# A transformer stack on one core: expert stages in blocks of 128 rows instead of 256, with a ring of four layer-1 banks and the layer-1 bias folded into the weights

**Profile.** The page is one execution under the profiler, slowest core; times in us unless marked ns, Lnnn a source line. Parts: engine busy times, 40 slices in busy tenths (PEclk is TensorE's granted clock), DMA queues, the critical chain, the costliest instruction groups (busy, mean ns, idle before and its releaser), DMA issues.

```text
span 1018.5 us, 21447 instructions
## 1 busy us (share of the span) xinstructions
PE 808.7 (79%) x6792; PEld 489.1 (48%) x6792; DVE 608.9 (60%) x2062; ACT 443.2 (44%) x762; POOL 529.0 (52%) x678
## 2 busy tenths in 40 slices
PE   3489998989898989888699937888888868699900
PEld 1133333333333333335289924667777745399900
DVE  2467777676777776647544423676887747454411
ACT  0166566666666565652044413443444312144400
POOL 6165656565656556344265234576765433455064
PEclk9999899898999999898989977997999959899955
DMA  9200000000000000004023410000000002123323
GB/s 281 85 2 1 0 0 0 0 0 0 0 0 0 0 0 0 2 1 133 17 68 73 60 47 13 12 14 8 11 8 1 2 0 84 31 75 70 63 82 88
DMA packets 41433, 33.90 MB, mean 33 GB/s; under 512 B 5056, under 2 KB 36176, under 8 KB 41376
## 3 DMA queue, kind: packets, MB, share of 16 engines
q1 hardware_dynamic: 36384, 22.90, 7.8%
q0 software_dynamic: 4992, 10.23, 4.7%
HBM read 20.80 MB, written 12.32 MB: 33 GB/s over the span
## 4 chain that ended last, share of the span: by engine, by line
PE 54%; DVE 21%; issue 10%; POOL 9%; ACT 3%; DMA 2%; DVEq 1%; SPq 1%; POOLq 0%
PE PS L1409 8%; PE PS L1394 4%; DVE masked L1669 4%; POOL work L789 4%; PE PS L1402 3%; PE PS L524 2%; PE PS L1418 2%; PE PS L1438 2%; PE PS L525 2%; PE PS L868 2%; PE PS L526 2%; PE PS L527 2%; PE PS L545 2%; PE PS L547 2%; PE PS L546 2%
## 5 line engine op out<-in xcount | busy, mean ns | idle before, releaser
L1669 DVE CUSTOM_DVE_ANT_0 masked<-PS,later 128x384 f32<-128x384 f32 (+3 forms) x512 | 236.7, 489 | 112.1 <-PE PS L1394 106.7
L1581 ACT ACTIVATE PR<-PS 128x1024 f32<-128x1024 f32 (+3 forms) x256 | 178.3, 709 | 108.0 <-PE PS L1402 106.5
L1394 PE MATMUL PS<-KQ 24*128 24x384 f16 (+3 forms) x512 | 129.7, 320 | 30.2 <-DVE QA L1669 17.5
L782 POOL DMA_INDIRECT work<-rows_x,source_i x92 | 87.3, 948 | 105.3 <-DVE source_i L732 50.8
L1814 POOL TENSOR_SCALAR_AFFINE_SELECT PR<-PR 128x512 f32<-128x512 f32 x128 | 81.5, 637 | 106.8 <-ACT PR L1581 106.6
L742 DVE SCALAR_TENSOR_TENSOR HL<-PS,HH 128x512 f16<-128x512 f32 x92 | 63.6, 691 | 83.5 <-ACT HH L584 83.5
L1409 PE MATMUL PS<-PR,VP 128*32 128x512 f32 (+3 forms) x1024 | 104.3, 481 | 1.0 <-POOL PR L1814 0.9
L789 POOL DMA_INDIRECT work<-sorted_y,place_i x64 | 61.9, 968 | 64.1 <-DMA sorted_y<-work 48.0
L584 ACT ACTIVATE HH<-PS 128x512 f16<-128x512 f32 x92 | 54.9, 597 | 84.7 <-PE PS L527 84.7
L1402 PE MATMUL PS<-KQ 32*128 32x256 f16 (+3 forms) x512 | 80.5, 314 | 1.1 <-ACT PR L1581 1.1
L1394 PEld LDWEIGHTS PS<-KQ 24*128 24x128 f16 x512 | 38.9, 92 | 82.0 <-DVE QA L1669 77.0
(11 more groups left out here) (230 smaller groups left out, 1809.5 us busy)
## 6 DMA issues: line engine op xcount, KB each, us to landing
sorted_y<-work SPq DMA_DIRECT2D x22, 256.0 KB, 2.4
rows_x<-XH SPq DMA_DIRECT2D x16, 256.0 KB, 2.6
X<-in_x SPq DMA_DIRECT2D x8, 256.0 KB, 5.1
XH<-in_w SPq DMA_DIRECT2D x1, 2048.0 KB
out<-X SPq DMA_DIRECT2D x8, 256.0 KB, 2.4
work<-rows_x,source_i POOLq DMA_INDIRECT x92, 2.6
work<-sorted_y,place_i POOLq DMA_INDIRECT x64, 2.5
ropecc<-in_rope_cos SPq DMA_DIRECT2D x1, 512.0 KB, 4.5
```

The source lines that it names most:

```text
L782: pool.indirect_dma_start(out=XS[:, q % 2, j, :], out_offset=None, in_=rows_x, in_offset=bass.IndirectOffsetOnAxis(source_i[:, i:i + 1], 0 ...
L1394: pe.matmul(PS[:, MX0 + m % 2, 0:n], KQ[r, g, 1, k * P:(k + 1) * P], KQ[r, g, 0, 0:n], start=True, stop=True).then_inc(mx_ready, 1)
L1581: nc.scalar.activation(PR[:, k % 2, 2 * p:2 * p + 2, 0:n], PS[:, SC0 + 2 * p:SC0 + 2 * p + 2, 0:n], ACT.Exp, scale=SCALE).then_inc(exp_don ...
L1669: nc.vector.tensor_tensor_reduce(out=masked[:, m % 2, 0:n], in0=PS[:, MX0 + m % 2, 0:n], in1=later[:, T - n:T], scale=-1.0, scalar=BIG, op ...
```

**Starting point.**

- median of 3 runs: 1030.12 us (1024.95 to 1042.28)
- profiled execution: 1020.7 us, span 1018.5 us
- mean granted TensorE clock over the span: 0.914
- busy share PE, VectorE, ScalarE, GpSimd: 79%, 60%, 44%, 52%
- matmuls of the first expert stage: 509.7 to 591.5 us of the span
- matmuls of the second expert stage: 884.8 to 966.9 us of the span
- from one quad's turn to the next on the chain of waits; the turn itself: 6.83 us; 0.44 us
- one gather of a tile on GpSimd, with the issue gap before it: 0.94 + 0.30 us
- the two instructions that split b1 on VectorE, between attention and experts: 0.42 and 0.68 us

**Task.**

```python
E, H, DFF = 8, 128, 512
x = _layernorm(hidden).reshape(-1, 128)                 # 4096 rows
gate_probs = softmax(x @ gate_w.T)
expert_idx = argmax(gate_probs, axis=-1)
expert_w = take_along_axis(gate_probs, expert_idx[:, None], axis=1)[:, 0]
for e in range(8):
    ye = relu(x @ w1[e] + b1[e]) @ w2[e] + b2[e]
    out = out + where((expert_idx == e)[:, None], ye * expert_w[:, None], 0.0)
```

**Modification.**

- A block is 128 rows, one tile. The list has at most 39 blocks (39 tiles) instead of 23 (46 tiles); a quad holds four blocks, so there are 10 quads instead of 12.
- Layer 1 of a block is 12 matmuls with 128 columns into one PSUM bank, out of a ring of four banks. Relu and its low part are one instruction each for a block, with 512 columns. HH and HL have four buffers.
- Layer 2 of a block is 13 matmuls, issued two blocks behind layer 1.
- The bias matmul of layer 1 is gone. A normalised row sums to zero, so its channel 0 is minus the sum of the others: channel 0 of each row is set to 1.0 (GpSimd, 8 small memsets per expert stage, ahead of the copy to HBM), rows 1 to 127 of w1 have w1's row 0 subtracted (GpSimd, one more 128x512 instruction per expert, during attention), and row 0 holds b1. Row 0 of each expert is loaded with a broadcast DMA. The splitting of b1 on VectorE is gone.

```diff
-BR = 2 * P
+BR = P
+RING = 4
+LAG = 2
@@ moe_sp
-                sp.wait_ge(moe_xhat, f * B + b + 1)
+                sp.wait_ge(constant_set, f * B + b + 1)
@@ moe_pe, hidden
-                pick = pick16[:, bass.ds(e * BR, BR)]
-                for half in range(2):
-                    pe.wait_ge(hidden_low, 2 * (NBLK * f + n) + half + 1)
-                    for c in (2 * half, 2 * half + 1):
-                        o = hidden_bank(n, half)[:, (c % 2) * BR:(c % 2 + 1) * BR]
-                        w1h, w1l = (expert_part(a, e, c) for a in (W1H, W1L))
-                        pe.matmul(o, w1h, xh, start=True, stop=False)
-                        pe.matmul(o, w1h, xl, start=False, stop=False)
-                        pe.matmul(o, w1l, xh, start=False, stop=False)
-                        mm = pe.matmul(o, B1[:, c * P:(c + 1) * P], pick, start=False, stop=True)
-                    mm.then_inc(hidden_psum, 1)
+                pe.wait_ge(hidden_low, NBLK * f + n + 1)
+                for c in range(FC):
+                    o = hidden_bank(n)[:, c * BR:(c + 1) * BR]
+                    w1h, w1l = (expert_part(a, e, c) for a in (W1H, W1L))
+                    pe.matmul(o, w1h, xh, start=True, stop=False)
+                    pe.matmul(o, w1h, xl, start=False, stop=False)
+                    mm = pe.matmul(o, w1l, xh, start=False, stop=True)
+                mm.then_inc(hidden_psum, 1)
@@ moe_pe, outputs
-                pe.wait_ge(hidden_low, 4 + 2 * (NBLK * f + n) + 2)
+                pe.wait_ge(hidden_low, RING + NBLK * f + n + 1)
...
-                for rows in range(BR // P):
-                    t = j * BR // P + rows
-                    o = PS[:, Y_BANK + q % 2, t * C:(t + 1) * C]
-                    hh, hl = ([a[:, n % 2, k * BR + rows * P:k * BR + (rows + 1) * P] for k in range(FC)] for a in (HH, HL))
-                    pe.matmul(o, pick, B2[:], start=True, stop=False)
-                    for k in range(FC):
-                        pe.matmul(o, hh[k], w2h[k], start=False, stop=False)
-                        pe.matmul(o, hl[k], w2h[k], start=False, stop=False)
-                        mm = pe.matmul(o, hh[k], w2l[k], start=False, stop=(k == FC - 1))
+                o = PS[:, Y_BANK + q % 2, j * C:(j + 1) * C]
+                pe.matmul(o, pick16[:, bass.ds(e * P, P)], B2[:], start=True, stop=False)
+                for k in range(FC):
+                    w2h, w2l = (expert_part(a, e, k) for a in (W2H, W2L))
+                    hh, hl = (a[:, n % RING, k * BR:(k + 1) * BR] for a in (HH, HL))
+                    pe.matmul(o, hh, w2h, start=False, stop=False)
+                    pe.matmul(o, hl, w2h, start=False, stop=False)
+                    mm = pe.matmul(o, hh, w2l, start=False, stop=(k == FC - 1))
@@ moe_pe, order of the blocks
-                if n % QB == 0 and n // QB + 1 < NQ:
+                if n % QB == 1 and n // QB + 1 < NQ:
                     turn(n // QB + 1, (n // QB + 1) % 2)
-                if n > 0:
-                    outputs(n - 1, experts[n - 1])
-            outputs(NBLK - 1, experts[NBLK - 1])
+                if n >= LAG:
+                    outputs(n - LAG, experts[n - LAG])
+            for n in range(NBLK - LAG, NBLK):
+                outputs(n, experts[n])
@@ moe_act and moe_dve
-                act.wait_ge(hidden_psum, 2 * (NBLK * f + n) + half + 1)
-                nc.scalar.activation(HH[:, n % 2, 2 * half * BR:2 * (half + 1) * BR], hidden_bank(n, half), ACT.Relu).then_inc(hidden_high, 1)
+                act.wait_ge(hidden_psum, NBLK * f + n + 1)
+                nc.scalar.activation(HH[:, n % RING], hidden_bank(n), ACT.Relu).then_inc(hidden_high, 1)
...
+                nc.vector.scalar_tensor_tensor(out=HL[:, n % RING], in0=hidden_bank(n), scalar=0.0, in1=HH[:, n % RING], op0=ALU.max, op1=ALU.subtract).then_inc(hidden_low, 1)
@@ moe_pool
+            for b in range(B):
+                pool.wait_ge(moe_turned, f * B + b + 1)
+                nc.gpsimd.memset(XH[:, b * TB:(b + 1) * TB, 0:1], 1.0).then_inc(constant_set, 1)
@@ loads, on SyncE
+            sp.dma_start(w1_row[1:P, :], d["w1"][0, 0, :].partition_broadcast(P - 1)).then_inc(row_in, 16)
+            sp.dma_start(w1[1:P], d["w1"].rearrange("e p f -> p e f")[1:P]).then_inc(weights_in, 16)
+            sp.dma_start(w1[0:1], d["b1"].unsqueeze(0)).then_inc(weights_in, 16)
...
+            for e in range(1, E):
+                sp.wait_ge(row_taken, e)
+                sp.dma_start(w1_row[1:P, :], d["w1"][e, 0, :].partition_broadcast(P - 1)).then_inc(row_in, 16)
@@ split_biases, on VectorE
-                nc.vector.tensor_copy(B1[:], b1_in[:])
-                nc.vector.tensor_tensor(B1[low], b1_in[low], B1[low], ALU.subtract)
@@ split_weights, on GpSimd
+                    if half == 0:
+                        pool.wait_ge(row_in, 16 * (b + 1))
+                        pool.sem_inc(waited, 1)
+                        nc.gpsimd.tensor_tensor(src[:, w], src[:, w], w1_row[:], ALU.subtract).then_inc(row_taken, 1)
+                        pool.wait_ge(row_taken, b + 1)
+                        pool.sem_inc(waited, 1)
                     nc.gpsimd.tensor_tensor(src[:, w], src[:, w], scale[:].broadcast_to([P, F]), ALU.mult).then_inc(high_done, 1)
```

More of the change, by code:

```diff
@@ L78, in shape_constants @@
         "later": later.astype(np.float32),
-        "pick16": np.repeat(np.stack([np.where(np.arange(P) % 32 == e, W1S, 0.0) * (np.arange(P) < 64) for e in range(E)], 1), BR, 1).astype(np.float16),
+        "pick16": np.repeat(np.stack([np.where(np.arange(P) % 32 == e, W1S, 0.0) * (np.arange(P) < 64) for e in range(E)], 1), P, 1).astype(np.float16),
         "upto32": (np.arange(P)[:, None] <= np.arange(P)[None, :]).astype(np.float32),
@@ L170, in block_program @@
         W2L = sb("W2L", [P, E * F], F16)
-        B1 = sb("B1", [P, F], F16)
         B2 = sb("B2", [P, C], F16)
-        pick16 = sb("pick16", [P, E * BR], F16)
+        pick16 = sb("pick16", [P, E * P], F16)
         w1scale = sb("w1scale", [P, 1], F32)
         w2scale = sb("w2scale", [P, 1], F32)
-        b1_in = sb("b1_in", [P, F], F32)
+        w1_row = sb("w1_row", [P, F], F32)
         b2_in = sb("b2_in", [P, C], F32)
@@ L220, in block_program @@
         XSL = sb("XSL", [P, 2, QUAD * P], F16)
-        HH = sb("HH", [P, 2, FC * BR], F16)
-        HL = sb("HL", [P, 2, FC * BR], F16)
+        HH = sb("HH", [P, RING, FC * BR], F16)
+        HL = sb("HL", [P, RING, FC * BR], F16)
         rows_x = nc.dram_tensor("rows_x", (B * T, C), F32).ap()
@@ L231, in block_program @@
         high_done = sem("high_done")
+        row_cleared = sem("row_cleared")
+        row_in = sem("row_in")
+        row_taken = sem("row_taken")
+        constant_set = sem("constant_set")
         bias_high = sem("bias_high")
@@ L431, in block_program, with hidden_bank @@
         T_BANK, Y_BANK, G_BANK, R_BANK = 0, 4, 6, 7
-        def hidden_bank(n, half):
-            return PS[:, (2, 6)[n % 2] + half, :]
+        def hidden_bank(n):
+            return PS[:, (2, 3, 6, 7)[n % RING], :]
         def moe_pe(pe, f):
@@ L530, in outputs @@
+                mm.then_inc(hidden_psum, 1)
             def outputs(n, e):
                 q, j = n // QB, n % QB
-                pe.wait_ge(hidden_low, 4 + 2 * (NBLK * f + n) + 2)
+                pe.wait_ge(hidden_low, RING + NBLK * f + n + 1)
                 if j == 0:
                     pe.wait_ge(y_out, f * NQ + q + 1)
-                pick = pick16[:, bass.ds(e * BR, P)]
-                w2h, w2l = ([expert_part(a, e, k) for k in range(FC)] for a in (W2H, W2L))
-                for rows in range(BR // P):
-                    t = j * BR // P + rows
-                    o = PS[:, Y_BANK + q % 2, t * C:(t + 1) * C]
-                    hh, hl = ([a[:, n % 2, k * BR + rows * P:k * BR + (rows + 1) * P] for k in range(FC)] for a in (HH, HL))
-                    pe.matmul(o, pick, B2[:], start=True, stop=False)
-                    for k in range(FC):
-                        pe.matmul(o, hh[k], w2h[k], start=False, stop=False)
-                        pe.matmul(o, hl[k], w2h[k], start=False, stop=False)
-                        mm = pe.matmul(o, hh[k], w2l[k], start=False, stop=(k == FC - 1))
+                o = PS[:, Y_BANK + q % 2, j * C:(j + 1) * C]
@@ L580, in high, with relu @@
                 nc.scalar.copy(XSH[:, par, 0:cols], PS[:, T_BANK + par, 0:cols]).then_inc(xs_high, 1)
-            def relu(n, half):
-                act.wait_ge(hidden_psum, 2 * (NBLK * f + n) + half + 1)
-                nc.scalar.activation(HH[:, n % 2, 2 * half * BR:2 * (half + 1) * BR], hidden_bank(n, half), ACT.Relu).then_inc(hidden_high, 1)
+            def relu(n):
+                act.wait_ge(hidden_psum, NBLK * f + n + 1)
+                nc.scalar.activation(HH[:, n % RING], hidden_bank(n), ACT.Relu).then_inc(hidden_high, 1)
             def out_quad(q):
@@ L594, in moe_act @@
             for n in range(NBLK):
-                relu(n, 0)
```

(38 more changed lines are left out.)

**Predicted.** TensorE was taken as the limit in both expert stages. Savings of 19.5 us a stage, 39 in all, with small terms beside them made -40: 1030.1 - 40 = 990 us, range 976 to 1008.

**Effect.** Change in run time: +5.9%.

| | before | after |
|---|---|---|
| median | 1029.63 us (1024.95 to 1042.28) | 1088.86 us (1083.57 to 1095.05) |
| profiled execution, its span | 1020.7, 1018.5 us | 1086.0, 1084.1 us |
| mean granted clock | 0.914 | 0.886 |

The ratio after to before is 1.0593, interval 1.0509 to 1.0678: 59 us slower, where 40 us faster had been forecast. The profiled execution of the kernel before was 9 us quicker than its median, that of the kernel after 3 us, so the two spans lie 65.6 us apart.

The account below looks back on a forecast made before the run.

Parts of the forecast that it names:

- a matmul of 128 columns at 0.055 us: TensorE, expert stages: a block after is 25 such matmuls, 1.38 us; a stage 58 instead of 79 us.
- The array's side of that sum: TensorE, expert stages: 39 x 1.38 + 10 x 0.44 = 58 us; 19.5 us saved a stage after give-backs.
- The named way to the other side: TensorE, expert stages: register arithmetic per tile makes 0.070 us a matmul, giving back 29 us; 1019 us; within 2%: 0.11.
- the split of b1 that goes away: VectorE, between attention and experts: two bias splits lost, saving about 1.1 us.
- GpSimd's added subtraction: GpSimd, mask work: 1.04 us in each of 8 batches, with idle time after it, counted as 1 us.
- ScalarE, VectorE and the gathers keep up: Expert stages, per quad of 5.95 us: gathers 5.0 us of GpSimd, ScalarE about 3.6, VectorE 3.5.
- 16 x 0.109 + 26 x 0.055: TensorE, expert stages before: matmul time of one block, put at 3.19 us.

**Why the prediction was wrong.**

- **Main cause, in attention: the load of w1 without its first partition.** The prediction took TensorE in the expert stages as the limit, counted 1 us for GpSimd's added work in attention, and did not price the weight loads at all. The change loads partitions 1 to 127 of w1 in one DMA. In the trace the next DMA is held for 82.65 us behind it, the 16 DMA engines are 0.07 busy (one sixteenth is 0.06) at 26 GB/s, and GpSimd waits 38.2 us for the loads queued behind it. With all 128 partitions in that DMA and b1 written over the first one later, attention ended 38.8 us earlier and the kernel took 1047.1 instead of 1088.9 us: 42 of the 59 us lost. By the Trainium skill, "DMA: Bandwidth & Descriptors", section "Why a DMA increments its semaphore by 16 and not by 1", such a DMA uses as many engines as the largest number up to 16 that divides the slowest dimension of both its source and its destination, which is one engine for 127 partitions; the share of 0.07 agrees.
- **The step that turned the expected gain into a loss: a matmul of 128 columns at 0.055 us.** The prediction took a block as 25 x 0.055 = 1.38 us and a stage as 19.5 us shorter, 62 us. It read the 0.055 from layer 2 of the kernel before, where the register arithmetic of a block (646 ns by its shown durations) is spread over 42 matmuls, 16 of them 0.11 us apart. There it was nearly all hidden: constant expert numbers in the kernel before took only 0.9 and 1.5 us off its stages. After, a block has nearly as much arithmetic (4 x 46 + 4 x 32 + 46 + 8 x 32 = 614 ns) for half the rows and only short matmuls. It stands in the stream: 0.11 to 0.12 us instead of 0.06 from one group of three to the next. A stage took 87.8 us. With w1 loaded in one DMA and constant expert numbers in place of registers, it took 60.3 us and the kernel 997.9 us, where the one load alone had 87.8 and 1047.1. The difference of 27.5 us a stage is 0.71 us a block, of which the arithmetic's own durations make up 0.61. What the last 0.1 is stays open.
- **The array's side of that sum was right.** With the arithmetic gone, the two stages took 60.3 and 60.6 us for a predicted 62, with starts 0.055 to 0.06 us apart. The Trainium skill gives 55.6 ns from start to start for back-to-back matmuls of 128 columns at the full clock ("TensorE: Matmul & The Clock Gate", section "Wait — 56ns, not 53.3ns?"); the rows agree.
- **The named way to the other side was the right one, sized too small.** The prediction's rival was that TensorE's instruction stream can't hold 0.055 us with the register arithmetic now done once per tile. It put the stream at 0.070 us a matmul and the kernel at 1019 us, and gave about one in ten to a time within 2% of the one before. From the stage lengths the arithmetic added 27.5 / (39 x 25) = 0.028 us a matmul, so the pace was about 0.083 us. The 27.5 us are more than the 19.5 expected to be saved in a stage, and the two stages became 6.2 and 6.5 us longer than before.
- **Taking work off VectorE cost time once.** The prediction credited 1.1 us for the split of b1 that goes away, as if all else there stayed. Before, the 12 filler matmuls between attention and the expert layer started 1 us later after attention's end and took 4.08 us, most of it at a granted clock of 0.58, and ended as the first normalised rows came. After, they ran at full clock in 2.75 us, TensorE was idle for 1.33 us, and the granted clock then stood at 0.50 (1.2 GHz) for some 20 us. The stretch from attention to the first layer 1 took 57.8 us instead of 49.8. With 20 fillers it took 47.7, with no idle time behind them and a clock of 1.00 for the first 34 us. So fillers that ended 1.33 us too early went with 8 to 10 us in the profiled executions; in the median of the whole kernel the gain of the eight fillers stays inside the intervals.
- **The folding of the bias was right.** Alone, in 256-row blocks and with all 128 partitions of w1 in one load, it took 10.7 and 10.5 us off the stages and the kernel to 0.987 times the time before.
- **GpSimd's added subtraction** took 1.27 us each time, not 1.04, and was counted as 1 us in all. Apart from the wait for the load, attention ended 8.2 us later than before. With one load it ended at 462 to 467.5 us, but unchanged attention code ended at 459.9 and at 465.6 in two executions, so what the subtraction costs stays open; it was not run alone.
- Right was that ScalarE, VectorE and the gathers keep up: with the stream dense, VectorE and ScalarE were busy 11 of 20 us, GpSimd 12.6.
- A small slip in the prediction's working: 16 x 0.109 + 26 x 0.055 is 3.17 us a block, not 3.19, which makes 0.4 us a stage and changes nothing above.

**What to carry to other kernels.**

When blocks shrink, count what is paid once per block on the sequencer (addresses from registers, loads of registers) against the array time of the block, not only columns: 0.6 us of arithmetic hid behind 3.2 us of matmuls and could not hide behind 1.4. Read the pace of a stream from the starts of matmuls, since their busy share stays near full with a third of the stream missing. A DMA that leaves out one partition of 128 is a different transfer: load all of it and overwrite the one row. And where work is taken away ahead of a stretch that needs TensorE at its full clock, look whether the fillers still reach to its first real matmul.

**What was not expected of the hardware.**

- A transfer of 127 partitions x 8 runs of 2 KB moved at 25 to 26 GB/s. With 128 partitions the 2048 KB landed 20.8 us after their issue, about 100 GB/s beside other loads, and all the DMA engines together moved 248 GB/s from 13 to 25 us.
- Register arithmetic between loads and matmuls shows as a gap of 0.05 to 0.06 us in the starts of TensorE at its full clock, for 64 to 78 ns of it per group of three matmuls. After a quad's turn (0.46 us from its start to the next matmul) the next 10 to 13 starts, in four turns between 592 and 620 us, are dense at 0.055 us before the gaps come back: the turn gives the sequencer time to run ahead by about that much.
- An idle time of 1.33 us, after 2.75 us of fillers at full clock, was followed within 3 us by the low clock, at which TensorE then stayed for some 20 us although the windows show it 10.00 and 9.62 of 10 us busy.
